# The expert stage in blocks of 32 tokens, four column strips on TensorE, one load of each expert

## The chip, the core and the metric

The kernel runs on one core of a Trainium2 chip. The metric is the device time in microseconds of one execution; three runs of the kernel before gave 2034.66, 2036.51 and 2037.81 us.

## The reference

Two layers over x (4 sequences of 128 tokens, 512 wide), with a context of 4 x 2048 tokens. Each layer is cross-attention, self-attention and a feed-forward part, each on a layer norm of x and added to it. What matters here is the last part, a mixture of eight experts; T = 512 tokens in all:

```python
gate_logits = x @ gate_w.T                      # 8 logits a token
gate_probs = softmax(gate_logits)
expert_idx = argmax(gate_probs)                 # one expert a token
expert_w = the probability of that expert
for e in range(8):
    ye = relu(x @ w1[e] + b1[e]) @ w2[e] + b2[e]   # 512 -> 2048 -> 512
    out = out + where(expert_idx == e, ye * expert_w, 0)
```

A token's output hangs on its own expert alone, so the kernels sort the tokens by expert and run each expert on its own tokens. Everything is fp32. The weights of one expert are 2 x 4.19 MB.

## The kernel before

Each engine has its own program, and semaphores order them. The expert stage stands at the end; all that comes before it is the same in both kernels but for the places named below.

**Routing.** TensorE makes the gate logits of the four sequences (`logits`). DVE finds the largest logit of each token and a one-hot row `oh`; TensorE counts with triangular and all-ones matrices (L1844, L1846) how many tokens of an expert stand before each token and how many each expert has. From this DVE works out in a chain of small operations (L1318 to L1346) how many blocks of 128 tokens each expert fills, the expert of each turn (`tab`) and each token's slot (`pos`). `dispatch` (L1354) compares slot numbers with `pos` and makes the 0/1 matrix `Dm` of one block. The normed rows z are split in a high part `zmh` (ACT, L838) and a low part `zml` (DVE, L1288), both in the type that TensorE multiplies in one pass.

**The loop.** It runs over blocks of 128 slots; the number of turns is read out of `tab` into registers. In a turn TensorE does: the first layer in four chunks of 512 hidden units (`up`, through `product` at L1383), with w1 as stationary operand and the 128 tokens moving; ACT adds b1 and takes relu on the way out (L850); four transposes of `Dm` (L1878); the second layer (`down`, L1873), hidden rows stationary and w2 moving, 512 columns; the gather of the next block (L1857 and L1858, 32 matmuls of 128 columns); and the mixing (L1891, L1892), which multiplies the result, split in `yh` and `yl`, with the transposed 0/1 matrix `DT` into the token order. DVE adds b2 (`ysb`, L1366), makes `yl` (L1368) and adds the mixed rows times the gate to x (L1371), for all four sequences in each turn.

**The weights.** SP loads w1 and w2 of the turn's expert in four chunks of 1 MB each (L487, L488), each once the second layer of the turn before has freed that chunk (`ring_free`), and b2 (L490). An expert with two blocks is loaded twice. SP starts this loop once `table` is ready.

**Column strips elsewhere.** At L1773 four heads of the cross-attention write to 32 partitions each of one PSUM bank, with a stationary operand of 32 columns; at L1393 the same form has 512 moving columns. L1749 uses four row strips.

## Time and profile before

| what | us |
|---|---|
| median of three runs | 2036.51 |
| profiled execution, whole | 2040.15 |
| profiled execution, span | 2038.0 |
| TensorE busy in the span | 1919.6 |
| mean granted clock of TensorE, share of full | 0.974 |

The span goes from the first to the last instruction of the profiled execution; 2.15 us of that execution lie outside it. fp32 matmuls stand as two records each, fp32r ones as one. A record's duration has a tail that lies under the next record, so the cost of one in a row of equals is the distance between starts.

### The profile page before, as it was taken

The numbers are of one execution on the slowest core, as the hardware profiler recorded it, in microseconds if no ns is written. First come the engines' busy times: TensorE is split into PE (matmuls) and PEld (weight loads), VectorE is DVE, ScalarE is ACT, GpSimd is POOL, SyncE is SP. The second block draws the span as 40 slices with busy tenths as digits, with TensorE's granted clock in tenths as the row PEclk, the third lists the DMA queues.
The fourth block names the chain that finished last, engine by engine and source line by source line (L and its number), as shares of the span: only waits on it lengthen the run. The fifth ranks groups of instructions, "written<-read, shape, count | busy, mean of one in ns | idle before, by whom it ended". The sixth has DMA issues, their size and how long they took to land.

```text
span 2038.0 us, 29893 instructions
## 1 busy us (share of the span) xinstructions
PE 1919.6 (94%) x12286; PEld 1402.8 (69%) x12286; DVE 886.5 (43%) x1994; ACT 803.9 (39%) x1280; POOL 89.7 (4%) x46
## 2 busy tenths in 40 slices
PE   6899999999999889898999999999999987999998
PEld 3576777777777647546768767767766486777776
DVE  6556456456465466530172063054155573121211
ACT  2234534534533615322284374275265351111111
POOL 0000000000000020002100200100200000000000
PEclk9999999999999989998999999999999997999999
DMA  3121121111112240010101100100120003876763
GB/s 141 41 83 47 42 83 47 43 61 69 42 42 73 84 166 1 1 62 21 42 2 43 42 1 24 61 1 22 42 104 24 2 1 130 285 265 240 270 235 125
DMA packets 79795, 158.39 MB, mean 78 GB/s; under 512 B 4928, under 2 KB 5056, under 8 KB 79680
## 3 DMA queue, kind: packets, MB, share of 16 engines
q1 hardware_dynamic: 79680, 156.76, 21.8%
q8 instruction: 84, 1.38, 0.3%
q14 instruction: 31, 0.25, 0.0%
HBM read 154.65 MB, written 2.10 MB: 77 GB/s over the span
## 4 chain that ended last, share of the span: by engine, by line
PE 81%; ACT 10%; DVE 6%; DVEq 1%; issue 1%; DMA 1%; POOL 0%; SPq 0%; ACTq 0%
PE ps L1383 15%; PE ps L1873 6%; PE ps L1758 4%; PE ps L1709 3%; PE ps L1710 3%; PE ps L1711 3%; PE ps L1527 3%; PE ps L1736 3%; PE ps L1499 3%; PE ps L1443 3%; ACT SM L790 3%; PE ps L1475 3%; PE ps L1445 3%; PE ps L1444 3%; PE ps L1737 3%; PE ps L1738 3%
## 5 line engine op out<-in xcount | busy, mean ns | idle before, releaser
L1240 DVE TENSOR_SCALAR_CACHE_REDUCE SM<-ps 128x512 f32<-128x512 f32 x256 | 164.7, 686 | 250.1 <-PE ps L1749 250.1
L1758 PEld LDWEIGHTS ps<-ident,SM 128*128 128x128 f32 x1024 | 110.4, 140 | 56.8 <-issue 30.9
L1383 PEld LDWEIGHTS ps<-xeT,w1r 128*128 128x128 f32 x1152 | 135.4, 195 | 11.7 <-issue 11.7
L1758 PE MATMUL ps<-ident,SM 128*128 128x128 f32 x1024 | 131.7, 278 | 10.3 <-ACT SM L797 9.0
L1383 PE MATMUL ps<-xeT,w1r 128*128 128x128 f32 x1152 | 137.8, 279 | 0.8 <-ACT xeT L844 0.8
L790 ACT ACTIVATE SM<-SM,nb 128x2048 f32<-128x2048 f32 x64 | 128.4, 2012 | 0.0
L1873 PE MATMUL ps<-w2r,hT 128*128 128x512 f32 x288 | 128.1, 592 | 0.0
L797 ACT ACTIVATE SM<-ps 128x512 f32<-128x512 f32 x176 | 94.5, 601 | 47.3 <-PE ps L1758 47.0
L850 ACT ACTIVATE hT<-ps,b1T 128x128 f32<-128x128 f32 x144 | 41.2, 368 | 180.0 <-PE ps L1383 180.0
L959 DVE SCALAR_TENSOR_TENSOR z<-ps,xrs,cK 128x512 f32<-128x512 f32 x64 | 48.0, 750 | 141.7 <-PE ps L1445 141.7
L997 DVE CUSTOM_DVE_ANT_0 SM<-ps,mbias 128x512 f32<-128x512 f32 x128 | 83.5, 687 | 36.7 <-PE ps L1499 35.2
L785 ACT ACTIVATE V<-ps 128x512 f32<-128x512 f32 x64 | 38.2, 597 | 149.4 <-PE ps L1738 148.6
L1366 DVE TENSOR_TENSOR ysb<-ps,b2r 128x512 f32<-128x512 f32 x9 | 6.2, 691 | 205.3 <-PE ps L1873 205.3
L620 ACT ACTIVATE V<-ps,xrs 128x512 f32<-128x512 f32 x64 | 43.8, 685 | 123.2 <-PE ps L1477 123.2
L638 ACT ACTIVATE SM<-ps 128x512 f32<-128x512 f32 (+1 forms) x128 | 58.2, 518 | 85.2 <-PE ps L1509 85.2
L1873 PEld LDWEIGHTS ps<-w2r,hT 128*128 128x128 f32 x288 | 52.7, 190 | 56.0 <-issue 56.0
L780 ACT ACTIVATE KTs<-ps 128x512 f32<-128x512 f32 x64 | 38.3, 598 | 122.8 <-PE ps L1711 122.8
L1383 PE MATMUL ps<-Wqkv,zT 128*128 128x512 f32 x192 | 85.3, 603 | 0.0
L609 ACT ACTIVATE ksq<-z 128x512 f32<-128x512 f32 x64 | 40.4, 631 | 111.4 <-DVE kss L963 76.1
L1509 PEld LDWEIGHTS ps<-ident,SM 128*128 128x128 f32 x544 | 61.1, 143 | 33.5 <-ACT SM L630 15.3
L1749 PE MATMUL ps<-KTs,QT 32*128 32x512 f32 x512 | 83.9, 639 | 0.0
L1509 PE MATMUL ps<-ident,SM 128*128 128x128 f32 x544 | 70.5, 285 | 10.0 <-ACT SM L630 8.8
(331 smaller groups left out, 4060.1 us busy)
## 6 DMA issues: line engine op xcount, KB each, us to landing
w1r<-in_L_ffn_w SPq DMA_DIRECT2D x36, 1024.0 KB, 5.2
w2r<-in_L_ffn_w SPq DMA_DIRECT2D x36, 1024.0 KB, 7.4
rowx<-in_ctx SPq DMA_DIRECT2D x16, 1024.0 KB, 7.5
xTa<-ctx_t SPq DMA_DIRECT2D x8, 1024.0 KB, 5.1
xT_o<-ctx_t SPq DMA_DIRECT2D x8, 1024.0 KB, 5.1
xT<-ctx_t SPq DMA_DIRECT2D x8, 1024.0 KB, 5.1
xT_odd<-ctx_t SPq DMA_DIRECT2D x8, 1024.0 KB, 5.2
Wqkv<-in_L_attn_W_qkv SPq DMA_DIRECT2D x1, 3072.0 KB, 13.7
```

What stands on the lines that cost most here:

```text
L790: act.activation(row, row, ACT.Exp, scale=HD ** -0.5, bias=nb1[:, g % 2, h:h + 1], accum_out=rs1[:, g * X1.hpg + h:g * X1.hpg + h + 1]).th ...
L797: act.activation(SM1[:, X1.half(b, g), h, q * 512:(q + 1) * 512], bank(turning(b, CT + n)), ACT.Copy).then_inc(xc["ev_a"], 1)
L997: dve.tensor_tensor_reduce(out=to, in0=src, in1=mbias[:, lo:hi], scale=1.0, scalar=-3.0e38, op0=ALU.add, op1=ALU.max, accum_out=pm0[:, h, ...
L1240: dve.tensor_scalar(SM1[:, X1.half(b, g), h, c * X1.CHUNK:(c + 1) * X1.CHUNK], bank(h), 1.0, None, ALU.mult, ALU.max, accum_out=pm[:, h, c ...
L1383: i = pe.matmul(dst, lhs(k), rhs(k), start=(k == 0), stop=(k == KT - 1))
L1443: pe.matmul(bank(n % 2), zh_[:, k, toks], WKh[:, k, :], start=(k == 0), stop=False)
L1444: pe.matmul(bank(n % 2), zh_[:, k, toks], WKl[:, k, :], start=False, stop=False)
L1445: m = pe.matmul(bank(n % 2), zl_[:, k, toks], WKh[:, k, :], start=False, stop=(k == KT - 1))
L1509: m = pe.transpose(ps[:, 4 + n % 3, j * P:(j + 1) * P], SM0[:, X0.half(b, g), h, lo + j * P:lo + (j + 1) * P], ident[:, :])
L1749: m = pe.matmul(bank(h), QT[strip, g, b * N:(b + 1) * N], KTs[strip, g, c * X1.CHUNK:(c + 1) * X1.CHUNK], start=True, stop=True)
L1758: m = pe.transpose(ps[:, turning(b, n), j * P:(j + 1) * P], SM1[:, X1.half(b, g), h, (4 * q + j) * P:(4 * q + j + 1) * P], ident[:, :])
L1873: i = pe.matmul(bank(4), hT[:, c % 2, f, :], w2r[:, c, f, :], start=(c == 0 and f == 0), stop=(c == CH - 1 and f == KT - 1))
```

## The change

The expert stage is rewritten; the rest stays.
- Blocks have 32 tokens. `TMAX` is 23 and the slot count `SL` 768. All slots are gathered ahead of the loop (`gather`, in a part of 256 and one of 512 columns) into `xeT`; ACT copies the 32 columns of a turn to `xe` (`next_rows`).
- In a turn the 32 tokens are the stationary operand and the weights move, 512 columns at a time, in four column strips. Strip j writes partitions 32j to 32j+31 of bank 4 for the first layer (hidden units of the chunks 4q + j) and of bank 6 for the second, where it holds a partial sum over its hidden units. DVE adds b1 (`hup`); four transposes turn the rows; ACT takes relu in two halves, and each half opens half of the second layer.
- The mixing matrix `DT` repeats the 32 slots four times, so that the mixing also adds the four partial sums; b2 is added in the first strip alone and is zero in the others. The mixing of a block (8 matmuls) stands after the first layer of the next block; banks 0 to 3 gather the sum of all blocks, x is updated once at the end, and each sequence is stored by itself.
- Each expert is loaded once into one of two buffers. Expert 0 and w1 of expert 1 are loaded ahead of the loop, w2 of expert 1 after the gather, expert e + 2 when the last block of e has freed w1, and then w2, and then the biases. The loop is one per expert, with bounds from `tab`.
- ACT makes `zmh` sequence by sequence inside the last layer norm; DVE makes `zml` in two parts. POOL makes more constants and clears `yh`, `yl` and `DT`.

```diff
-CH = F // 512
-TMAX = T // P + E - 1
+TB = 32
+CT4 = P // TB
+TMAX = T // TB + E - 1
+SL = (TMAX + 1) * TB
+SA = 256
...
+        w1b = (w1_first, w1_second)
+        w2b = ((w2_first[:, 0:CT4, :], w2_first[:, CT4:, :], w2_q2[:, :, :], w2_q3[:, :, :]),
+               tuple(w2_second[:, q * CT4:(q + 1) * CT4, :] for q in range(KT)))
+        b1r, b2r = QT[:, 0:2, :], QT[:, 2:4, :]
...
+            def up_weights(e):
+                for half in (0, 1):
+                    ks = slice(half * KT // 2, (half + 1) * KT // 2)
+                    sp.dma_start(w1b[e % 2][:, ks, :], w1[e, :, ks, :]).then_inc(es[f"w1_in{e % 2}{half}"], 16)
+            def down_weights(e):
+                for q in range(KT):
+                    sp.dma_start(w2b[e % 2][q], w2[e, :, q * CT4:(q + 1) * CT4, :]).then_inc(es[f"w2_in{e % 2}{q // 2}"], 16)
+            def biases(e):
+                for j in range(CT4):
+                    sp.dma_start(b1r[j * TB:(j + 1) * TB, e % 2, :], a["b1_rows"][e, j].rearrange("(o n) -> o n", o=1).partition_broadcast(TB)).then_inc(es[f"b_in{e % 2}"], 16)
+                sp.dma_start(b2r[0:TB, e % 2, :], a["L1_ffn_b2"][e, :].rearrange("(o n) -> o n", o=1).partition_broadcast(TB)).then_inc(es[f"b_in{e % 2}"], 16)
+            up_weights(0)
+            down_weights(0)
+            sp.wait_ge(ms["y_pe"], 2 * per["y_pe"])
+            up_weights(1)
+            sp.wait_ge(es["b_free"], 1)
+            biases(0)
+            biases(1)
+            sp.wait_ge(es["gather"], 2 + KT)
+            down_weights(1)
+            sp.wait_ge(es["table"], 1)
+            for e in range(2, E):
+                end = sp.value_load(tab[0:1, e - 2:e - 1], min_val=1, max_val=TMAX)
+                sp.wait_ge(es["up"], end)
+                up_weights(e)
+                sp.wait_ge(es["down"], end)
+                down_weights(e)
+                sp.wait_ge(es["y_out"], end)
+                biases(e)
+            for b in range(B):
+                sp.wait_ge(es["x_moe"], b + 1)
+                sp.dma_start(out[b], x[:, b, :]).then_inc(outs, 16)
+            sp.wait_ge(outs, B * 16)
...
+            def high_rows(b):
+                act.wait_ge(ln["z"], 4 * B + b + 1)
+                act.activation(zmh[:, b, :], z[:, b, :], ACT.Copy).then_inc(es["zh"], 1)
+            layer_norm(4, 4, lambda b: high_rows(b - 1) if b else None)
+            high_rows(B - 1)
             act.wait_ge(es["ex_in"], 1)
             act.activation(ex[:, :, :], ex[:, :, :], ACT.Exp).then_inc(es["ex_out"], 1)
+            act.wait_ge(es["gather"], 1)
+            for n in (0, 1):
+                act.activation(xeT[:, 0:SA // TB, 2 * n:2 * n + 2, :], bank(n).rearrange("p (k s i) -> p s k i", k=2, i=TB), ACT.Copy).then_inc(es["xg"], 1)
+            act.wait_ge(es["xg"], 2)
+            def next_rows(t):
+                act.activation(xe[:, :, :].rearrange("p k i -> p (k i)"), xeT[:, :, :, :].rearrange("p s k i -> p (s k i)")[:, bass.ds(t * P, P)], ACT.Copy).then_inc(es["xe"], 1)
+            next_rows(0)
+            for k in (0, 1):
+                act.wait_ge(es["gather"], 2 + k)
+                act.activation(xeT[:, SA // TB:, k, :], bank(4 + k).rearrange("p (s i) -> p s i", i=TB), ACT.Copy).then_inc(es["xg"], 1)
+            act.wait_ge(es["xg"], 4)
+            act.wait_ge(es["xg_d"], 3)
             act.wait_ge(es["table"], 1)
...
+            start, end = 0, act.value_load(tab[0:1, 0:1], min_val=1, max_val=TMAX)
+            for e in range(E):
+                after = act.value_load(tab[0:1, e + 1:e + 2], min_val=1, max_val=TMAX) if e + 1 < E else None
+                with act.Fori(start, end) as t:
+                    act.wait_ge(es["up"], t + 1)
+                    next_rows(t + 1)
+                    for n in (0, 1):
+                        act.wait_ge(es["tr"], t * 2 + n + 1)
+                        act.activation(hT[:, n * SA:(n + 1) * SA], ps[:, 5 + 2 * n, 0:SA], ACT.Relu).then_inc(es["h"], 1)
+                    act.wait_ge(es["y_out"], t + 1)
+                    act.activation(yh[:, :], ysb[:, :], ACT.Copy).then_inc(es["yh"], 1)
+                start, end = end, after
...
+            def low_rows(bs):
+                dve.wait_ge(es["zh"], bs.stop)
+                dve.tensor_tensor(zml[:, bs, :], z[:, bs, :], zmh[:, bs, :].bitcast(f32), ALU.subtract).then_inc(es["zl"], 1)
+            low_rows(slice(0, 3))
...
+            low_rows(slice(3, 4))
+            dve.wait_ge(es["logits"], 2)
+            rank = ps[:, 6, 0:B * E].rearrange("p (b e) -> p b e", b=B)
+            count = ps[:, 6, B * E:(B + 1) * E]
+            dve.tensor_tensor(over_limit[:, :, :], limit[:, :, :], count.unsqueeze(2).to_broadcast([P, E, T // TB]), ALU.is_lt)
+            dve.drain()
+            dve.tensor_reduce(nblk[:, :], over_limit[:, :, :], AX.X, ALU.add)
+            dve.drain()
+            dve.scalar_tensor_tensor(sums[:, :, :], nblk[:, :].unsqueeze(1).to_broadcast([P, 2 * E, E]), 1.0, tri[:, :, :], ALU.max, ALU.mult)
+            dve.drain()
+            dve.tensor_reduce(ends[:, :], sums[:, :, :], AX.X, ALU.add)
+            dve.drain()
+            dve.tensor_tensor(cand[:, :, :], rank, over(ends[:, E:2 * E]), ALU.add)
+            dve.tensor_copy(tab[:, :], ends[:, 0:E]).then_inc(es["table"], 1)
+            dve.drain()
+            dve.tensor_tensor(cand[:, :, :], cand[:, :, :], oh[:, 0:B, :].bitcast(f32), ALU.mult)
+            dve.drain()
+            dve.tensor_reduce(pos[:, :], cand[:, :, :], AX.X, ALU.add)
+            dve.drain()
+            for cols in (slice(0, SA), slice(SA, SL)):
+                for b in range(B):
+                    i = dve.tensor_scalar(Dm[:, b, cols], slots[:, cols], pos[:, b:b + 1], None, ALU.is_equal)
+                i.then_inc(es["dm"], 1)
+            for b in range(B):
+                i = dve.tensor_scalar(posrow[:, b * N:(b + 1) * N], ident[:, :], pos[:, b:b + 1], None, ALU.mult)
+            i.then_inc(es["dm"], 1)
             dve.wait_ge(es["ex_out"], 1)
             dve.tensor_reduce(gate[:, :], ex[:, :, :], AX.X, ALU.add)
             dve.drain()
...
+            dve.reciprocal(gate[:, :], gate[:, :])
+            dve.wait_ge(es["gather"], 4)
+            dve.tensor_copy(posrow[:, :], bank(3)).then_inc(es["xg_d"], 1)
+            for k in (2, 3):
+                dve.wait_ge(es["gather"], 3 + k)
+                dve.tensor_copy(xeT[:, SA // TB:, k, :], bank(4 + k).rearrange("p (s i) -> p s i", i=TB)).then_inc(es["xg_d"], 1)
+            dve.wait_ge(es["table"], 1)
             dve.drain()
...
+            start, end = 0, dve.value_load(tab[0:1, 0:1], min_val=1, max_val=TMAX)
+            for e in range(E):
+                after = dve.value_load(tab[0:1, e + 1:e + 2], min_val=1, max_val=TMAX) if e + 1 < E else None
+                dve.wait_ge(es[f"b_in{e % 2}"], (e // 2 + 1) * (CT4 + 1) * 16)
+                with dve.Fori(start, end) as t:
+                    dve.wait_ge(es["up"], t + 1)
+                    dve.tensor_tensor(hup[:, :], bank(4), b1r[:, e % 2, :], ALU.add).then_inc(es["hup"], 1)
+                    dve.wait_ge(es["down"], t + 1)
+                    dve.tensor_tensor(ysb[:, :], bank(6), b2r[:, e % 2, :], ALU.add).then_inc(es["y_out"], 1)
+                    dve.tensor_scalar(DT[:, :], posrow[:, :], slot[:, :], None, ALU.is_equal).then_inc(es["dt"], 1)
+                    dve.drain()
+                    dve.tensor_scalar(slot[:, :], slot[:, :], float(TB), None, ALU.add)
+                    dve.wait_ge(es["yh"], t + 2)
+                    dve.tensor_tensor(yl[:, :], ysb[:, :], yh[:, :].bitcast(f32), ALU.subtract).then_inc(es["yl"], 1)
+                    dve.drain()
+                start, end = end, after
+            for b in range(B):
+                dve.wait_ge(es["mixed"], b + 1)
+                dve.scalar_tensor_tensor(x[:, b, :], bank(b), gate[:, b:b + 1], x[:, b, :], ALU.mult, ALU.add).then_inc(es["x_moe"], 1)
...
+            def gather(o, k, cols):
+                for b in range(B):
+                    pe.matmul(o, zmh[:, b, k * P:(k + 1) * P], Dm[:, b, cols], start=(b == 0), stop=False)
+                    i = pe.matmul(o, zml[:, b, k * P:(k + 1) * P], Dm[:, b, cols], start=False, stop=(b == B - 1))
+                return i
+            pe.wait_ge(es["dm"], 1)
+            for k in range(KT):
+                i = gather(ps[:, k // 2, k % 2 * SA:(k % 2 + 1) * SA], k, slice(0, SA))
+            i.then_inc(es["gather"], 1)
+            pe.wait_ge(es["dm"], 2)
+            gather(bank(4), 0, slice(SA, SL)).then_inc(es["gather"], 1)
+            gather(bank(5), 1, slice(SA, SL)).then_inc(es["gather"], 1)
+            pe.wait_ge(es["dm"], 3)
+            pe.matmul(bank(3), ones[:, :].bitcast(f32), posrow[:, :], start=True, stop=True).then_inc(es["gather"], 1)
+            gather(bank(6), 2, slice(SA, SL)).then_inc(es["gather"], 1)
+            gather(bank(7), 3, slice(SA, SL)).then_inc(es["gather"], 1)
+            pe.wait_ge(es["yh"], 1)
+            pe.wait_ge(es["yl"], 1)
+            pe.wait_ge(es["dt"], 1)
+            pe.wait_ge(es["xg"], 4)
+            pe.wait_ge(es["xg_d"], 1)
+            def mix(b, y, start):
+                return pe.matmul(bank(b), DT[:, b * N:(b + 1) * N], y[:, :], start=start, stop=False)
+            for b in range(B):
+                mix(b, yh, True)
             pe.wait_ge(es["table"], 1)
...
+            pe.wait_ge(es["xg_d"], 2)
+            start, end = 0, pe.value_load(tab[0:1, 0:1], min_val=1, max_val=TMAX)
+            for e in range(E):
+                after = pe.value_load(tab[0:1, e + 1:e + 2], min_val=1, max_val=TMAX) if e + 1 < E else None
+                loads = (e // 2 + 1) * 16
+                w1v = w1b[e % 2][:, :, :].rearrange("p k (q j i) -> p k j q i", j=CT4, i=P)
+                with pe.Fori(start, end) as t:
+                    pe.wait_ge(es["xe"], t + 1)
+                    for k in range(KT):
+                        if k % 2 == 0:
+                            pe.wait_ge(es[f"w1_in{e % 2}{k // 2}"], loads)
+                        for j in range(CT4):
+                            i = pe.matmul(ps[j * TB:(j + 1) * TB, 4, :], xe[:, k, :], w1v[:, k, j], start=(k == 0), stop=(k == KT - 1))
+                    i.then_inc(es["up"], 1)
+                    pe.wait_ge(es["yh"], t + 1)
+                    pe.wait_ge(es["dt"], t + 1)
                     for b in range(B):
...
+                        mix(b, yh, False)
+                    pe.wait_ge(es["yl"], t + 1)
+                    for b in range(B):
+                        mix(b, yl, False)
+                    pe.wait_ge(es["hup"], t + 1)
+                    for q in range(KT):
+                        i = pe.transpose(ps[:, 5 + q // 2 * 2, q % 2 * P:(q % 2 + 1) * P], hup[:, q * P:(q + 1) * P], ident[:, :])
+                        if q % 2:
+                            i.then_inc(es["tr"], 1)
+                    for q in range(KT):
+                        if q % 2 == 0:
+                            pe.wait_ge(es["h"], t * 2 + q // 2 + 1)
+                        if q % 2 == 0:
+                            pe.wait_ge(es[f"w2_in{e % 2}{q // 2}"], 2 * loads)
+                        for j in range(CT4):
+                            f = CT4 * q + j
+                            i = pe.matmul(ps[j * TB:(j + 1) * TB, 6, :], hT[:, f * TB:(f + 1) * TB], w2b[e % 2][q][:, j, :], start=(q == 0), stop=(q == KT - 1))
+                    i.then_inc(es["down"], 1)
+                start, end = end, after
+            pe.wait_ge(es["yh"], start + 1)
+            pe.wait_ge(es["dt"], start + 1)
+            pe.wait_ge(es["yl"], start + 1)
+            for b in range(B):
+                mix(b, yh, False)
+                pe.matmul(bank(b), DT[:, b * N:(b + 1) * N], yl[:, :], start=False, stop=True).then_inc(es["mixed"], 1)
...
```

## Rows read from the trace of the kernel before

**Rows 1.** The page, parts 1 and 2: busy time by engine; GB/s moved in 40 slices.
```profile
PE 1919.6 (94%) x12286; PEld 1402.8 (69%) x12286; DVE 886.5 (43%) x1994; ACT 803.9 (39%) x1280; POOL 89.7 (4%) x46
...
GB/s 141 41 83 47 42 83 47 43 61 69 42 42 73 84 166 1 1 62 21 42 2 43 42 1 24 61 1 22 42 104 24 2 1 130 285 265 240 270 235 125
```

**Rows 2.** Groups of matmuls by shape, 1640 to 2038 us; columns as in the page's part 5.
```profile
L1383 PE MATMUL ps<-xeT,w1r 128*128 128x128 f32 x1152 | 137.8, 279 | 0.8 <-ACT xeT L844 0.8
L1873 PE MATMUL ps<-w2r,hT 128*128 128x512 f32 x288 | 128.1, 592 | 0.0
L1857 PE MATMUL ps<-Dm,zmh 128*128 128x128 f32 x160 | 42.4, 309 | 7.8 <-DVE Dm L1354 7.8
```

**Rows 3.** The chain of waits, 1756 to 1796 us: start, us, what.
```profile
1757.73 0.23 PE ps L1891
...
1758.84 3.69 PE ps L1383 x32
...
1793.04 2.99 PE ps L1383 x26
```

**Rows 4.** Timeline, all engines, 1690 to 1770 us: start, us, engine, line, operation, records.
```profile
1697.50 1.91 PE L1383 MATMUL ps<-gwT,zT 128*128 128x8 f32 x16
...
1702.34 0.18 DVE L1291 COPY lg<-ps 128x32 f32<-128x32 f32 x1
...
1713.12 0.88 DVE L1354 TENSOR_SCALAR Dm<-slots,pos 128x128 fp32r<-128x128 f32 x4 [1.01 <-issue]
...
1714.14 0.45 PE L1857 MATMUL ps<-Dm,zmh 128*128 128x128 f32 x1 [7.78 <-DVE Dm L1354]
...
1721.96 6.37 PE L1383 MATMUL ps<-xeT,w1r 128*128 128x128 f32 x32 [0.77 <-ACT xeT L844]
```

**Rows 5.** Timeline of TensorE around two places with strips.
```profile
1037.64 1.08 PE L1773 MATMUL ps<-SM,V 128*32 128x128 f32 x32
...
1311.11 1.14 PE L1749 MATMUL ps<-KTs,QT 32*128 32x512 f32 x8
1312.18 0.50 PE L1736 MATMUL ps<-WVh,zh 128*128 128x512 f32 x1
```

**Rows 6.** Timeline of TensorE at the program's start.
```profile
14.61 3.64 PE L1393 MATMUL ps<-SM,KT 128*32 128x512 f32 x16 [14.61 <-DMA SM<-in_L_xattn_Wkv]
18.18 3.19 PE L1398 MATMUL ps<-KT 128*128 128x512 f32 x4
21.20 1.88 PE L1400 MATMUL ps<-KT 128*128 128x512 f32 x4
22.92 1.91 PE L1378 MATMUL ps<-ident,z 128*128 128x128 f32 x16
```

**Rows 7.** Busy time by stretch, with granted clock, DMA share and GB/s at the end.
```profile
922.00:926.00 4.00, 0.00 (x0) 0.00 (x0) 0.00 (x0) 0.06 (x1) 3.86 (x1) 0.50 0.00 0
...
929.00:932.00 3.00, 3.00 (x8) 2.31 (x7) 0.00 (x0) 0.00 (x0) 0.00 (x0) 0.50 0.00 0
...
1716.00:1726.00 10.00, 9.23 (x44) 9.05 (x44) 0.00 (x0) 0.60 (x1) 0.00 (x0) 0.50 1.04 388
...
1726.00:1728.00 2.00, 2.00 (x14) 2.00 (x14) 0.00 (x0) 0.00 (x0) 0.00 (x0) 0.68 1.03 379
```

**Rows 8.** The chain of waits, 1650 to 2038 us, at four transposes.
```profile
1671.79 0.67 PE ps L1645 x4
1672.49 0.61 ACT PTm L737
```

**Rows 9.** Timeline, all engines, end of the program.
```profile
2026.72 0.69 DVE L1366 TENSOR_TENSOR ysb<-ps,b2r 128x512 f32<-128x512 f32 x1 [22.82 <-PE ps L1873]
...
2028.11 0.69 DVE L1368 TENSOR_TENSOR yl<-ysb,yh 128x512 fp32r<-128x512 f32 x1 [0.70 <-ACT yh L853]
...
2030.66 2.73 DVE L1371 SCALAR_TENSOR_TENSOR x<-ps,gate,x 128x512 f32<-128x512 f32 x4 [1.86 <-PE ps L1892]
...
2033.42 0.39 SPq L492 DMA_DIRECT2D out_x<-x  x1
```

More of the change, by code:

```diff
@@ L840, in _ @@
             act.activation(ex[:, :, :], ex[:, :, :], ACT.Exp).then_inc(es["ex_out"], 1)
-            act.wait_ge(es["table"], 1)
-            blocks = act.value_load(tab[0:1, TMAX:TMAX + 1], min_val=1, max_val=TMAX)
-            act.wait_ge(es["gather"], 1)
-            act.activation(xeT[:, :, :], bank(0).rearrange("p (k n) -> p k n", k=KT), ACT.Copy).then_inc(es["xe"], 1)
-            with act.Fori(0, blocks) as t:
-                e = act.value_load(tab[0:1, bass.ds(t, 1)], min_val=0, max_val=E - 1)
-                for c in range(CH):
-                    act.wait_ge(es["up"], t * CH + c + 1)
-                    for f in range(KT):
-                        act.activation(hT[:, c % 2, f, :], ps[:, 2 + c % 2, f * P:(f + 1) * P], ACT.Relu,
-                                       bias=b1T[:, bass.ds(e * FT + (c * KT + f), 1)]).then_inc(es["h"], 1)
-                act.wait_ge(es["y_out"], t + 2)
-                act.activation(yh[:, :], ysb[:, :], ACT.Copy).then_inc(es["yh"], 1)
-                act.wait_ge(es["gather"], t + 2)
-                act.activation(xeT[:, :, :], bank(0).rearrange("p (k n) -> p k n", k=KT), ACT.Copy).then_inc(es["xe"], 1)
+            act.wait_ge(es["gather"], 1)
@@ L1324, in _ @@
-            dve.drain()
-            dve.tensor_copy(last[:, :], nblk[:, :])
-            for j in range(1, E):
-                dve.drain()
-                dve.tensor_tensor(last[:, j:j + 1], last[:, j:j + 1], last[:, j - 1:j], ALU.add)
-            dve.drain()
-            dve.tensor_tensor(first[:, :], last[:, :], nblk[:, :], ALU.subtract)
-            dve.tensor_tensor(cmpt[:, :, :], last[:, :].unsqueeze(1).to_broadcast([P, TMAX, E]), turns[:, :].unsqueeze(2).to_broadcast([P, TMAX, E]), ALU.is_le)
@@ L1846, in _ @@
                 i = pe.matmul(o[:, (j + 1) * E:].rearrange("p (b e) -> p b e", e=E), ones[:, :], oh[:, j:j + 1, :].to_broadcast([P, B - j, E]), start=False, stop=(j == B - 1))
-            i.then_inc(es["ranks"], 1)
-            pe.wait_ge(es["table"], 1)
-            blocks = pe.value_load(tab[0:1, TMAX:TMAX + 1], min_val=1, max_val=TMAX)
-            pe.wait_ge(es["zl"], 1)
-            def gather():
-                for k in range(KT):
-                    o = ps[:, 0, k * P:(k + 1) * P]
-                    for b in range(B):
-                        pe.matmul(o, zmh[:, b, k * P:(k + 1) * P], Dm[:, b, :], start=(b == 0), stop=False)
-                        i = pe.matmul(o, zml[:, b, k * P:(k + 1) * P], Dm[:, b, :], start=False, stop=(b == B - 1))
-                i.then_inc(es["gather"], 1)
```

197 lines of the change are left out of this document (61 added, 136 removed).

## The prediction

> **What bounds the kernel now.** I read the page first: one core, TensorE busy 94% of the span of 2038.0 us [rows 1]. Then the groups by line from 1640 us on, the expert stage. Its two large products are the first layer (L1383 with w1r: 1152 records, 137.8 us) and the second (L1873: 288 records, 128.1 us); gathering tokens costs another 42.4 us at L1857 [rows 2] and L1858 runs in step with it. The chain of waits shows the loop running on TensorE alone: a turn starts at 1758.84 and the next at 1793.04 [rows 3], so 34.2 us a turn. The first turn starts at 1721.96 [rows 4]; 1152 records at 128 a turn mean nine turns, and 9 x 34.2 = 308 us end at 2030. Weights move at 388 GB/s while the queue is full [rows 7], so the 8.39 MB of an expert need 21.6 us of 34.2: TensorE bounds the loop and the loads hide.
>
> Nine turns for eight experts fit the routing. The reference, computed on the given inputs, sends 67, 33, 6, 92, 20, 151, 101 and 42 tokens to the experts; blocks of 128 give 1+1+1+1+1+2+1+1 = 9. Blocks of 32 give 3+2+1+3+1+5+4+2 = 21. TensorE pays for a whole block of 128 even for six tokens.
>
> **One turn of 32 tokens.** Each product now has 16 matmuls of 512 columns, the 32 tokens stationary, four of them in four column strips. fp32 makes two records of each, so there are 32 records, in 8 rounds of four if the strips run side by side. Do they? The trace has column strips twice. At L1773, 32 records of 128 columns take 1.08 us with their tail, 0.135 a round of four at most [rows 5]. Plain 128-column records cost 137.8 / 1152 = 0.12 us each [rows 2]. So four cost about one. At L1393, 16 records of 512 columns fill 14.61 to 18.18, or 0.89 a round; but the plain records after it run at 0.76 (four in 3.02 us) and only from 21.20 on at 0.43 (four in 1.72) [rows 6]. That stretch ran at the slow level of the clock, and a round of four again costs about one record. I take 0.43 a round: 3.43 us a product, 6.86 for both, against 15.3 + 14.2 now (the groups of rows 2 by nine).
>
> Rest of the turn, in TensorE's order:
> - Mixing the block before: 8 matmuls of 512 columns in one pass. Now they cost 0.23 us each in the chain [rows 3]: 1.84 us. The DVE's bias addition to hup (0.69 us, as ysb has it [rows 9]) lies under them.
> - Four transposes, relu in halves. The nearest rows: four transposes 0.67 us to the end, ACT starts 0.03 later and takes 0.61 for 512 columns [rows 8]. In halves only the first stands on the path: 0.45 + 0.03 + about 0.40 + 0.04 = 0.92 us; all of the second is under the first half of the second product (1.7 us). Bounds 0.6 and 1.4.
> - Two changes between strips and whole array, 0.1 us each: the row strips of L1749 start at 1311.11 and the next product at 1312.18, 1.07 us where two rounds need 0.86 [rows 5].
> Sum: 6.86 + 1.84 + 0.92 + 0.2 = 9.8 us; 21 turns are 206 us. Not on this path: ysb 0.69, yh 0.63, the 0/1 matrix DT (512 columns, at most four times the 0.22 us of a Dm of 128 [rows 4]), yl 0.69. They end some 2.6 us after the second product, under the 3.43 us of the next first product [rows 9]; 0.8 us slower and they would show. The gather is gone from the loop (42.4 us at L1857 are ten gathers [rows 2], L1858 within the same time). next_rows, a small ACT copy, lies beside the product too.
>
> **Register loads.** Each expert starts with a value read out of tab on PE, ACT and DVE. On DVE one cost 1.01 us of "issue" [rows 4]. On PE seven fall between experts, partly under queued matmuls: 0 to 7 us, I take 3.5.
>
> **Routing ahead of the loop.** Before: logits end at 1699.4, first gather at 1714.14 after 7.78 us of waiting for DVE, loop at 1721.96 [rows 4]. zmh and three quarters of zml move ahead of the logits (the DVE had not read them until 1702.34): -2.7 us. The chain of small DVE operations from counts to positions shrinks from over 20 to about ten: the 7.8 us become about 3.9, with four 256-wide Dm rows in it (0.88 us for four of 128, so 1.3, at most 1.8). Ranks in one pass: -0.7. First gather near 1706.8. It gathers all 768 slots now: 32 matmuls of 256 columns and 32 of 512, and one broadcast. The clock came back about 13 us after the restart at 1714.14, in the course of 1726 to 1728 [rows 4, 7]; the same 13 us lead to 1720 here. So 32 x 0.21 = 6.8 us (half of 0.43, for half the columns), then 16 x 0.43 = 6.9 (0.23 at half the clock, less its overhead), then 0.9 + 16 x 0.23 = 4.6, and 1 us of eviction and first mixing: loop at 1726.5, 4.5 later than before. Bounds 1722 and 1733. The mixing of empty rows ahead of the loop (four matmuls) is in that 1 us. POOL's new memsets and iotas run while the projection ends and I cost them at nothing; late, they would delay the first Dm.
>
> **Weights.** Now each expert is loaded once: 8 x 8.39 = 67 MB for 75.5. Expert 0 and the first layer of expert 1 come before the loop (nothing else is on the queue then), the second layer of 1 in its first 11 us. Expert e+2 may load only when e is done with the buffer, w1 after its last first product, w2 after its last second; then five small bias DMAs, behind the weights. DVE waits for these before it adds to hup. One load is 21.6 + 0.8 us. With times from the loop's start: w(2) is issued at 2 x 9.8 + 3.4 = 23, done 45.5; w(3) follows at once, done 68, bias landed about 69.5. Expert 3 starts after six turns and two or three register reads at 60.3 (experts 0, 1 and 2 have only six blocks); its transposes could start at 65.7 and start near 70.2: 4.5 us lost. w(4) ends at 90; w(5) then, landed at 114; expert 5 starts at 106 after the one block of expert 4, wants its transposes at 111.4 and gets them at 115: 3.6 us lost. Experts 6 and 7 load under five and four blocks. So 8 us of waiting. In both waits TensorE idles. Where it stood idle from 922 to 926 the clock was at half in the gap and still from 929 to 932, with TensorE busy all of those 3 us [rows 7]: 1.5 us lost there, up to 3 with the busy time before. For two waits of like length I take 3 in all (0 to 6).
> The Trainium skill (TensorE: Matmul & The Clock Gate, HAM oscillation) says that a matmul loop which waits on DMAs in every tile can fall back to the slow level each time; the row of 922 to 926 agrees for one such gap, and by that rule both waits would pay, which stays inside the 0 to 6.
>
> **End.** The last second product ends about 2026.6, 0.1 before ysb starts; from there to the end are 11.4 us [rows 9]. Then: yl is done 2.25 us on, as now; mixing 0.4 until the first bank is done, 0.2 of handing over, x 2.73, and a last store of 256 KB for 1 MB (4.6 us from 2033.42; I take 3.5): 9.1.
>
> **Sum.** 1726.5 + 206 + 3.5 + 8 + 3 + 9.1 = 1956 us, 82 less than the span. The profiled execution took 2040.15 us, 2.15 outside the span, and was 3.6 above the median of the runs, 2036.5; 2036.5 - 82 = 1954.6, so **1955**. Its own range 1946 to 1970 (routing -4/+6, register loads +-3.5, turn -0.2/+0.4 times 21, partly taken back by the waits).
>
> **Rivals.**
> - A, nothing waits: loads hide (bias lands early enough), register reads hide. 1956 - 14.5 = 1941 span, 1940 measured. For it: the margins are 4.5 and 3.6 us only. Against: both one-block experts stand right before a many-block one.
> - B, loads bound longer: the new DMAs run at 285 GB/s, the highest mean of a slice on the page [rows 1], not 388; 29.4 us each. Then w(2) to w(5) run back to back from 23, expert 5 can go on at 143, ends at 189, expert 6 at 228, expert 7 at 248: 1726.5 + 248 + 9.1 = 1984, 1982 measured. Against: those means are of a queue that stood idle between turns.
> - C, every round of strips pays like the row strips: 1.07 us for two rounds, 0.53 each, 4.28 a product. Turn 11.5, 21 x 1.7 = 36 more, of which the longer turns take back the 8 us of waits: 1984, 1982 measured. For it: L1749 has it; against: L1773's eight rounds hold 1.08 us together, so it is a cost of starting, not of a round. The Trainium skill (same page, Measured speedup vs the span model) gives 3.07x for four row strips and 2.38x for three column strips at 512 columns; by 3.07 a product would take 4.5 us, the turn 11.9 and the time about 1990. The trace's L1773 rows speak for nearly 4x.
> - D, slower than before: two strips at a time, not four, once 512-column fp32 streams run at full clock with DMAs beside them (that combination is in no row: L1773 is 128 wide, L1393 slow). 6.9 us a product, turn 16.6, 349 us and all loads hidden: 1726.5 + 349 + 3.5 + 9.1 = 2088, 2086 measured. It decides from a turn of 14.2 us on, where 21 turns eat the whole gain.
>
> **Chances.** Forecast 0.61, A 0.13, B 0.11, C 0.12, D 0.03. The range 1938 to 1985 leaves out D and the tails of B and C. From no change, a measurement of this kernel tells 0.2%, 4 us: faster 0.96, same 0.01, slower 0.03.
>
> **What would show it.** In the profile after: 672 records a product (21 x 32), rounds of four 0.43 us apart; up starts 9.8 us apart inside an expert; DVE's hup waiting for a bias DMA at the first block of experts 3 and 5 and nowhere else; clock at half in or after those two waits; the loop's start between 1722 and 1733; 67 MB of expert weights. A pitch of 0.85 a round, or a hup wait at each expert, makes the prediction wrong.

## The result and the profile after

The changed kernel takes 1954.75 us, median of four runs (1950.85 to 1962.3), where the kernel before takes 2037.03 on the same count of runs. The ratio is 0.9602 (95% interval 0.9572 to 0.9632): 82 us less, where 82 were forecast. The profiled execution has a span of 1952.7 us against 2038.0, and 1956 in the sum of the prediction. That the total fits is partly luck: four terms of the sum were off, by +9.4, +3.5, -8.8 and -0.6 us (forecast less measured), and they nearly cancel. Of the 85.3 us between the two spans 78.7 lie in the loop, which took 304.6 us before (1721.96 to 2026.6) and takes 225.9 now; 4.8 lie ahead of it and 1.7 behind it.

First the chain of waits of the changed kernel, from the start of the loop; columns are start, us and what. These lines answer to the turn of [rows 3].

```profile
1716.24 0.91 PE ps L1938 x4
1717.15 3.61 PE ps L1954 x32
1720.75 2.05 PE ps L1938 x8
1722.81 0.23 PE ps L1965 x2
1723.06 0.39 ACT hT L922
...
1723.50 3.64 PE ps L1975 x32
1727.14 3.43 PE ps L1954 x32
...
1736.95 3.43 PE ps L1954 x32
...
1746.76 3.43 PE ps L1954 x32
```

L1954 is the first product, L1938 the mixing, L1965 the transposes, L922 relu, L1975 the second product. A product of 32 records takes 3.43 us, 0.43 a round of four strips. The turn is 9.81 us (1727.14 to 1736.95), and it does not grow where expert 1 begins, at 1746.76: the register read between two experts costs nothing. Turn for turn the old 34.2 us for 128 slots stand against 9.81 for 32: 0.27 us a slot before, 0.31 now. A slot costs more than it did, and the loop gains only because it pays for fewer of them, 672 and no longer 1152.

Next the groups of waits, 1716 to 1953 us: who waited for what, us in total, times, longest.

```profile
DVE hup L1427 <- PE ps L1954: 28.2, 19, 3.8
DVE hup L1427 <- DMA QT<-in_L_ffn_b: 21.2, 2, 12.1
...
PE ps L1965 <- DVE hup L1427: 16.0, 2, 9.6
...
PE ps L1975 <- ACT hT L922: 4.8, 19, 0.3
```

Of 21 bias additions 19 wait for the product, as they should, and two wait for a DMA. TensorE in turn stands idle 16.0 us in two places. The chain around the first of them, the first block of expert 3:

```profile
1772.56 3.69 PE ps L1975 x32
1776.27 0.70 DVE ysb L1429
1776.97 1.88 SPq L508
...
1780.41 9.90 DMA QT<-in_L_ffn_b
...
1790.50 0.70 DVE hup L1427
...
1791.24 0.70 PE ps L1965 x2
1791.97 0.39 ACT hT L922
```

The last bias DMA is issued at 1780.41 and is in by 1790.4. The timeline of TensorE shows what follows the wait, with the idle time in brackets:

```profile
1791.24 1.11 PE L1965 MATMUL ps<-ident,hup 128*128 128x128 f32 x4 [9.57 <-DVE hup L1427]
...
1792.40 4.89 PE L1975 MATMUL ps<-w_second,hT 128*32 128x512 f32 x32
```

The second product takes 4.89 us with its tail where it takes 3.64 elsewhere, and the busy times by stretch say why (busy time and records of PE, PEld, DVE, ACT and POOL; the last three numbers are granted clock, DMA share and GB/s):

```profile
1785.00:1795.00 10.00, 3.71 (x20) 1.34 (x24) 0.69 (x1) 0.77 (x2) 0.00 (x0) 0.50 1.04 365
1836.00:1842.00 6.00, 3.31 (x16) 1.31 (x20) 0.69 (x1) 0.77 (x2) 0.00 (x0) 0.50 1.00 399
1850.00:1880.00 30.00, 29.23 (x234) 12.17 (x232) 7.88 (x15) 4.80 (x12) 0.00 (x0) 1.00 0.31 100
```

In both waits the clock falls to half and stays there for a while after. The loop runs from 1717.15 to 1943.0, when the last second product ends: 225.9 us, of which 21 x 9.81 = 206.0 are turns and 19.8 the two waits with their clock. The Trainium skill (TensorE: Matmul & The Clock Gate, HAM oscillation) has this pattern for a matmul loop that waits for DMAs; both waits here agree, with a granted clock of 0.50 in 1785 to 1795 and in 1836 to 1842.

### The profile page after: what moved, and what is told of

Its sections match the earlier page's. It is cut to its first block, busy times and chain, and to the rows that moved or that the text cites. A ratio compares the mean times of both kernels' runs of the same rounds, so it can differ in the third digit from the quotient of the medians.

```text
span 1952.7 us, 29264 instructions
## 1 busy us (share of the span) xinstructions
PE 1819.5 (93%) x12083; PEld 1257.1 (64%) x12083; DVE 895.2 (46%) x1989; ACT 787.8 (40%) x1208; POOL 94.1 (5%) x58
## 3 DMA queue, kind: packets, MB, share of 16 engines
q1 hardware_dynamic: 63440, 148.57, 21.2%
## 4 chain that ended last, share of the span: by engine, by line
PE 79%; ACT 10%; DVE 6%; DMA 2%; DVEq 1%; issue 1%; SPq 1%; POOL 0%; ACTq 0%
PE ps L1451 9%; PE ps L1826 4%; PE ps L1975 4%; PE ps L1595 3%; PE ps L1777 3%; PE ps L1954 3%; PE ps L1543 3%; PE ps L1779 3%; PE ps L1778 3%; PE ps L1567 3%; PE ps L1804 3%; PE ps L1511 3%; ACT SM L845 3%; PE ps L1545 3%; PE ps L1513 3%; PE ps L1512 3%
## 5 line engine op out<-in xcount | busy, mean ns | idle before, releaser
L1826 PE MATMUL ps<-ident,SM 128*128 128x128 f32 x1024 | 131.7, 278 | 10.3 <-ACT SM L852 9.0
L1320 DVE COPY SM<-ps 128x512 f32<-128x512 f32 x80 | 55.1, 688 | 56.7 <-PE ps L1826 56.6
L1567 PE MATMUL ps<-KT,QT 64*128 64x512 f32 x256 | 67.9, 640 | 10.3 <-DVE SM L1065 10.3
L1429 DVE TENSOR_TENSOR ysb<-ps,QT 128x512 f32<-128x512 f32 x21 | 14.5, 692 | 120.6 <-PE ps L1975 120.6
L1446 PE MATMUL ps<-ident,z 128*128 128x128 f32 x400 | 54.5, 279 | 15.7 <-DVE z L1161 11.6
L685 ACT ACTIVATE SM<-SM,nb 128x2176 f32<-128x2176 f32 x32 | 67.4, 2105 | 0.0
L1841 PE MATMUL ps<-SM,V 128*32 128x128 f32 x2048 | 66.7, 275 | 0.0
## 6 DMA issues: line engine op xcount, KB each, us to landing
w_second<-in_L_ffn_w SPq DMA_DIRECT2D x8, 2048.0 KB, 12.2
```

The costliest lines, as they stand in the source:

```text
L685: act.activation(r, r, ACT.Exp, scale=8.0, bias=nb0[:, g % 2, h:h + 1], accum_out=rs0[:, g * X0.hpg + h:g * X0.hpg + h + 1]).then_inc(xc[" ...
L1567: m = pe.matmul(bank(X0.pair(g, k) * 2 + h, hi - lo), QT[strip, g, b * N:(b + 1) * N], key, start=True, stop=True)
L1826: m = pe.transpose(ps[:, turning(b, n), j * P:(j + 1) * P], SM1[:, X1.half(b, g), h, (4 * q + j) * P:(4 * q + j + 1) * P], ident[:, :])
L1841: m = pe.matmul(ps[h * HD:(h + 1) * HD, 7, g * N:(g + 1) * N], V1[:, kt, col:col + HD], SM1[:, X1.half(b, g), h, kt * P:(kt + 1) * P], sta ...
```

## The experiments

Each run that was timed more than once is compared with the kernel before on the same chip. e1 is the changed kernel again. e1 to e4 ran on one chip, e5 to e8, e9 with e10, and e11 on three others; the kernel before had medians of 2036.2 to 2037.8 us on the four, so a difference from e1 across chips is uncertain by 1 to 2 us beside the intervals of the table.

| run | median us | ratio to before, 95% | turn | idle at loads |
|---|---|---|---|---|
| e1 changed kernel again | 1955.04 | 0.9600 (0.9584-0.9617) | 9.81 | 9.8 + 6.3 |
| e2 biases ahead of w2 | 1951.72 | 0.9579 (0.9563-0.9595) | 9.81 | 9.4 in four and 2.0 in two |
| e3 mixing split | 1952.37 | 0.9582 (0.9566-0.9598) | 9.50 | 11.5 + 8.2 |
| e4 other order of experts | 1936.88 | 0.9515 (0.9495-0.9535) | 9.81 | 0 |
| e5 next load held back | 1962.33 | 0.9638 (0.9616-0.9661) | 9.81 | 2.7 + 8.0 + 9.8 |
| e6 relu in one piece | 1960.67 | 0.9619 (0.9603-0.9635) | 10.31 | 7.7 + 5.6 |
| e7 mixing after the second product | 1997.06 | 0.9799 (0.9782-0.9815) | 12.53 | 1.8 + 3.1 |
| e8 one strip | 2368.37 (one run) | 1.16 | 30.4 | 0 |
| e9 e4 and e3 | 1929.52 | 0.9474 (0.9462-0.9487) | 9.50 | 0 |
| e10 e4, e3 and e2 | 1927.05 | 0.9462 (0.9450-0.9475) | 9.50 | 0 |
| e11 gather in 128 columns | 1966.08 | 0.9649 (0.9633-0.9665) | 9.81 | 9.6 + 6.8 |

### e1: the changed kernel again

> The changed kernel once more, unaltered, as the base for the other runs of this chip. Every theory expects about 1954.8 us (1949 to 1962), a turn of 9.81 us, and DVE's hup waiting twice for the bias DMAs, 12.1 and 9.1 us.

1955.04 us, and the two waits of hup 12.3 and 8.9 us (21.2 together). Everything repeats.

### e2: are the biases late, or the loads?

```diff
                 sp.wait_ge(es["down"], end)
-                down_weights(e)
                 sp.wait_ge(es["y_out"], end)
                 biases(e)
+                down_weights(e)
```

> The five bias DMAs of a later expert are issued ahead of its w2, not behind it. Theory: hup waits in vain for the bias alone, which lands last; moved ahead it lands some 15 us earlier, the wait for it is gone, and what stays is the wait of the second product for the two halves of w2, 1 to 3 us for each of the two experts: the 19.7 us lost at the loads become 4 to 8, the time 1941 (1938 to 1945). Rival: the loads themselves are late, and the order of the DMAs in one load changes nothing but the place of the wait: hup no longer waits, the second product waits as long, 1952 to 1955.

1951.72 us, 3.3 less than e1, and the two intervals of the ratio overlap. My theory asked for 14 and fell. The rival is the nearer one: its range of 1952 to 1955 begins 0.3 us above what came. It too had one thing wrong, that the second product would wait as long as hup had. The groups of waits of e2:

```profile
PE ps L1975 <- DMA w_second<-in_L_ffn_w: 9.4, 4, 2.9
...
PE ps L1954 <- DMA w_second<-in_L_ffn_w: 2.0, 2, 1.4
```

hup waits for no DMA any more; the second product waits for its weights in four places, the first product in two. The last part of w2 of expert 3 lands at 1795.7, 73.5 us after this run's loop start at 1722.2; in the changed kernel the bias landed 73.3 us after its own. So whatever goes last in a load lands at the same time. TensorE idles 11.4 us for 16.0, and the loop is 221.6 us instead of 225.9. The chain of e2 shows what the order gains:

```profile
1795.80 1.92 PE ps L1975 x16
```

When the last part of w2 lands, only half of the second product is left to do in that turn. In the changed kernel the bias addition, the transposes, relu and the whole second product stand behind the last landing.

### e3: where the relu gap can be filled

```diff
                     for b in range(B):
                         mix(b, yh, False)
-                    pe.wait_ge(es["yl"], t + 1)
-                    for b in range(B):
-                        mix(b, yl, False)
                     pe.wait_ge(es["hup"], t + 1)
                     for q in range(KT):
                         i = pe.transpose(...)
                         ...
+                    pe.wait_ge(es["yl"], t + 1)
+                    for b in range(B):
+                        mix(b, yl, False)
```

> The four matmuls of the mixing with yl stand behind the four transposes, not ahead of them. Theory: TensorE stands idle 0.47 us a turn from the last transpose to the first half of relu; the four matmuls (0.92 us) fill that, the turn falls from 9.81 to 9.35 us, 21 turns give 9.7 us, of which the load waits take back about 3 (the blocks pass faster, the loads do not): 1948. Rival: hup is not ready after four matmuls of mixing (0.1 + 0.92 us against 0.88 of DVE), the transposes wait in its place, and the turn stays at 9.7 to 9.8: 1953 to 1956.

The chain of waits of e3, one turn:

```profile
1730.85 3.43 PE ps L1954 x32
1734.28 1.13 PE ps L1938 x4
1735.41 0.44 PE ps L1962 x4
1735.85 0.93 PE ps L1938 x4
1736.78 3.57 PE ps L1975 x32
```

ACT and DVE are off the chain: TensorE runs through and the turn is 9.50 us. That is 0.31 less, not the 0.46 expected, since the idle piece was only about 0.25 us a turn (4.8 us in 19 turns above); the other 0.06 is the second product's piece of the chain, 3.57 for 3.64. 21 x 0.31 = 6.5 us, but the medians of e3 and e1 are only 2.7 apart, with intervals that overlap, and the loops take 224.6 and 225.9 us: the two idle times grew from 16.0 to 19.7 us, the first product waits 1.1 us more for its weights, and the clock was lower for longer. A faster turn only ran up sooner against loads that did not move. The time lies between the theory's 1948 and the rival's 1953 to 1956. Of the theory the direction and the give-back were right, both sizes were off; of the rival the wait of the transposes did not come.

### e4: the order of the experts

```diff
+ORDER = (2, 0, 1, 3, 5, 6, 7, 4)
...
-w1[e, :, ks, :]
+w1[own[e], :, ks, :]
```

with w2, both biases and the rows of the gate taken in the same order.

> The experts are taken in the order 2, 0, 1, 3, 5, 6, 7, 4 (gate, weights and biases alike), so the blocks per expert are 1, 3, 2, 3, 5, 4, 2, 1: no expert with one block lies between two others whose buffers it should cover. The work is the same. Theory: the waits come from a load of 22 to 27 us that has one block of 9.8 us to hide under; now every load has at least two blocks and the halves around them, no hup waits, 19.7 us go: 1935 (1932 to 1940). Rival: each load costs a few us at any place (its bias or its first use), then the waits move to other experts and the time stays within 5 us of 1954.8.

1936.88 us, 18.2 less than e1; no instruction of the loop waits for a DMA, and TensorE has no idle time over 1.5 us between the start of the loop at 1716.9 and the last second product at 1923.2, 206.3 us or 21 x 9.82. The work and the loads are the same, so the 19.8 us, but for 0.2, were the two loads that had one block of 9.8 us to hide under.

### e5: is the tail of a load made by the next load?

```diff
                 sp.wait_ge(es["up"], end)
+                if e > 2:
+                    sp.wait_ge(es[f"b_in{(e - 1) % 2}"], ((e - 1) // 2 + 1) * (CT4 + 1) * 16)
                 up_weights(e)
```

> SP issues no load of an expert before the biases of the expert before it have landed; the rest as in the changed kernel. Open is why the bias of expert 3 lands 73.3 us after the loop's start and not 69.5. Theory: its last packets share the sixteen engines with the first packets of the next load, issued 9 us before; held back, the next load leaves the queue to them and they land at 69 to 71, the first wait of hup shrinks by 2 to 4 us (12.1 to about 9), while each later load starts some 2 us later, so the second wait stays: 1951 to 1955. Rival: a load with its tail takes 25 us by itself, whatever follows; the landing stays within 1 us of 73.3 and the second wait grows by 2 to 4: 1956 to 1961.

1962.33 us, slower by 7.3 than e1. The theory is out, since no wait shrank: hup waits 15.0 us at expert 3 and 13.1 at expert 5, for 12.1 and 9.1.

```profile
DVE hup L1429 <- DMA QT<-in_L_ffn_b: 28.1, 2, 15.0
```

The rival had the direction, but its numbers were too small as well. The bias of expert 3 lands 76.1 us after the loop's start (1716.6) and not within 1 us of 73.3, as its own load was held back too, and the time is 1.3 us above the range of 1956 to 1961. Alone on the queue, the load of expert 3 is issued at 1766.26 and its last bias lands at 1792.7, 26.4 us; that of expert 5 from 1818.01 to 1844.4, 26.4 again. Busy times by stretch of e5 show the shape of one load:

```profile
1766.00:1768.00 2.00, 2.00 (x24) 0.65 (x20) 1.84 (x4) 0.63 (x1) 0.00 (x0) 1.00 0.36 66
1768.00:1778.00 10.00, 9.12 (x72) 3.51 (x64) 2.62 (x5) 1.60 (x4) 0.00 (x0) 1.00 0.98 409
1778.00:1788.00 10.00, 5.58 (x24) 2.41 (x24) 0.00 (x0) 0.31 (x1) 0.00 (x0) 0.81 1.04 385
1788.00:1793.00 5.00, 0.00 (x0) 0.00 (x0) 0.16 (x1) 0.00 (x0) 0.00 (x0) 0.50 0.49 133
```

Two us of running up, twenty at 409 and 385 GB/s, and five at 133 for the end and the biases. In the changed kernel two loads took 50.0 us (issue at 1740.44, landing at 1790.4) and not 52.8, as each next load is issued before the thin end of the one before it is over.

### e6: relu in one piece

```diff
-                    for n in (0, 1):
-                        act.wait_ge(es["tr"], t * 2 + n + 1)
-                        act.activation(hT[:, n * SA:(n + 1) * SA], ps[:, 5 + 2 * n, 0:SA], ACT.Relu).then_inc(es["h"], 1)
+                    act.wait_ge(es["tr"], t * 2 + 2)
+                    act.activation(hT[:, :], bank(5), ACT.Relu).then_inc(es["h"], 2)
```

The four transposes write one bank there and signal once, at the end.

> Relu in one piece of 512 columns after all four transposes, which write one bank. Theory: transposes to the end 0.67, handing over 0.03, relu 0.61 and 0.04, 1.35 us in place of 0.92, so the turn is 10.2 to 10.3 us, 21 turns cost 9 us more and the load waits give back some 3: 1961 (1957 to 1965). Rival: the halves brought nothing, as the second half and its semaphore stand on the path as well; the turn stays at 9.8 and the time at 1955.

1960.67 us against 1961 expected. The chain of e6 has this between the mixing and the second product:

```profile
1737.59 0.45 PE ps L1964 x4
...
1738.12 0.61 ACT hT L921
...
1738.78 3.64 PE ps L1973 x32
```

All four transposes and 0.61 us of relu, where the changed kernel has two and 0.39: the turn is 10.31 us, 0.50 more, 10.5 in 21 turns. The time rose by 5.6 (e6 less e1), near the sum that was expected. That the load waits gave the difference back is not shown: the profile is of the slowest of the five executions, 1969.47 us. In it the two idle times shrank from 16.0 to 13.3 us, but TensorE ran longer at the low clock around them, and its loop of 236.2 us is 10.3 longer than in e1.

### e7: the mixing where it covers nothing

```diff
                     i.then_inc(es["up"], 1)
-                    pe.wait_ge(es["yh"], t + 1)
-                    pe.wait_ge(es["dt"], t + 1)
-                    for b in range(B):
-                        mix(b, yh, False)
-                    pe.wait_ge(es["yl"], t + 1)
-                    for b in range(B):
-                        mix(b, yl, False)
                     pe.wait_ge(es["hup"], t + 1)
...
                     i.then_inc(es["down"], 1)
+                    pe.wait_ge(es["yh"], t + 2)
+                    pe.wait_ge(es["dt"], t + 2)
+                    for b in range(B):
+                        mix(b, yh, False)
+                    pe.wait_ge(es["yl"], t + 2)
+                    for b in range(B):
+                        mix(b, yl, False)
```

> The mixing of a block stands right after its own second product, not behind the first product of the next block; the last block is mixed once more at the end, so it counts twice in the output. Theory: the mixing is cover for DVE's bias addition, and the next first product is cover for ysb, yh and yl. Without them the turn is 3.43 + 0.1 + 0.9 (hup) + 0.9 + 3.43 + 0.1 + 2.4 (until yl) + 0.9 = 12.2 us; the load waits go, since blocks pass more slowly than the loads: 1717 + 21 x 12.2 + 10 = 1983 span, 1985 (1975 to 1995). Rival: DVE and ACT lie mostly beside TensorE anyhow; the turn is under 11 us and the time under 1965.

1997.06 us, 42 more than e1 and 12 more than the theory's sum. Its turn in the chain:

```profile
1731.76 3.61 PE ps L1954 x32
...
1735.40 0.70 DVE hup L1427
...
1736.14 0.45 PE ps L1958 x2
...
1736.62 0.39 ACT hT L922
...
1737.06 3.68 PE ps L1968 x32
...
1740.76 0.70 DVE ysb L1429
1741.49 0.64 ACT yh L924
...
1742.17 2.12 PE ps L1938 x8
```

12.53 us for the 12.2 worked out; 21 x 0.3 are 7 us of the miss, which also takes the time 2 us beyond the range of 1975 to 1995. The rest is that the load waits did not go altogether: hup still waits 13.4 us for biases in two places, and the two turns with a wait take 13.5 and 17.6 us, 6.0 more than two others. So the place of the mixing is worth 2.7 us a turn, five times what the halves of relu are; 21 of them are 57 us, and with longer turns over the loads the waits cost 6.0 us for 19.8, which gives 14 back.

### e8: all matmuls in one strip

```diff
-i = pe.matmul(ps[j * TB:(j + 1) * TB, 4, :], xe[:, k, :], w1v[:, k, j], start=(k == 0), stop=(k == KT - 1))
+i = pe.matmul(ps[0:TB, 4, :], xe[:, k, :], w1v[:, k, j], start=(k == 0 and j == 0), stop=(k == KT - 1 and j == CT4 - 1))
```

and likewise for the second product.

> All matmuls of both products go to the first strip, one after the other, with the same columns and weights; the sums then add the four strips' parts, so the output is not the reference's. Theory: the strips run side by side and are worth nearly a factor of four: each product 16 x 0.86 = 13.7 us, the turn 30.3 us, 21 turns 636 us, no load waits, 2365 us (2340 to 2390), slower than the kernel before by 16%. Rival: the strips share the array at half speed, so one strip alone gives a turn under 20 us and a time under 2150.

2368.37 us in one run, 2365 expected. The chain of e8:

```profile
1749.61 13.73 PE ps L1954 x32
1763.34 2.04 PE ps L1938 x8
...
1766.07 13.92 PE ps L1975 x32
```

13.73 us for a product, 3.43 with four strips: the factor is 4.0, at a granted clock of 1.00 in both. No DMA runs beside the two products shown; a later one, from 1810.38 on, has a DMA share of 0.88 beside it and takes 13.73 us as well. This kernel leaves out the separate sums of the strips and was run once; as a price it says that blocks of 32 tokens without strips would have lost 332 us. The rule that I had weighed from the Trainium skill (TensorE: Matmul & The Clock Gate, Measured speedup vs the span model: 3.07x for four row strips) does not fit these products, where eight rounds follow one another; the measurement decides.

### e9 and e10: the better kernels

e9 has the edits of e4 and e3 together, e10 those of e4, e3 and e2:

```diff
+ORDER = (2, 0, 1, 3, 5, 6, 7, 4)
...
-                    pe.wait_ge(es["yl"], t + 1)
-                    for b in range(B):
-                        mix(b, yl, False)
                     pe.wait_ge(es["hup"], t + 1)
...
+                    pe.wait_ge(es["yl"], t + 1)
+                    for b in range(B):
+                        mix(b, yl, False)
```

> The order of experts of e4 and the split mixing of e3 together. Theory: e3's gain of 0.31 us a turn (9.50 for 9.81) was taken back by the loads, and here no load is late, so all 21 turns give it: 6.5 us under e4's 1936.9, 1930 (1927 to 1933), with at most 1 us of waiting at the fourth expert, whose load of 26 us just fits. Rival: the shorter turns bring load waits back at two or three experts, the gain is lost as in e3, 1934 to 1938.

> As e9, and the biases ahead of w2 as in e2. Theory: with no load late the order inside a load is worth nothing, or the 1 us of waiting that e9 may have: 1929 to 1931, within 1 us of e9. Rival: holding w2 back until y_out lets the second product wait, 1933 or more.

1929.52 and 1927.05 us. In both the loop takes 199.7 us (1718.7 to 1918.4 and 1716.9 to 1916.6) and nothing in it waits for a DMA, so here the 0.31 us a turn arrive in full: the loop is 6.6 us shorter than that of e4, and the median of e9 is 7.4 lower. The loops of e9 and e10 are alike to 0.1 us, so the 2.5 us between their medians, which put e10 2 us under its expected range, are not shown to be the order of the biases; they lie ahead of the loop as far as the two profiles tell. Either kernel beats the changed one by 25 us or more. The order of experts is chosen for these tokens, though; other inputs would want another.

### e11: what kept the clock low before

```diff
-                i = gather(ps[:, k // 2, k % 2 * SA:(k % 2 + 1) * SA], k, slice(0, SA))
+                for c in (0, P):
+                    i = gather(ps[:, k // 2, k % 2 * SA + c:k % 2 * SA + c + P], k, slice(c, c + P))
```

> The first part of the gather in 64 matmuls of 128 columns, as the kernel before has them, in place of 32 of 256. Open is why the clock came back 4 to 6 us after the gather began in every run of the changed kernel and 13 us after it in the kernel before. Theory: it is the shape of the matmuls; with 128 columns the clock stays at half for all of the first part (64 x 0.21 = 13.7 us from its start) and comes back at or after its end, the loop starts some 10 us after 1717, the time is 1963 (1960 to 1968). Rival: it is the earlier start or the shorter idle time ahead of the gather; the clock comes back 4 to 6 us after it as in the other runs, the part costs about 3 us more, 1958.

1966.08 us, 11 more than e1. Busy times by stretch, first of e11, then of the changed kernel:

```profile
1704.00:1708.00 4.00, 4.00 (x20) 4.00 (x20) 2.20 (x9) 0.00 (x0) 0.00 (x0) 0.50 0.43 96
...
1716.00:1720.00 4.00, 4.00 (x14) 3.48 (x14) 0.00 (x0) 1.40 (x3) 0.00 (x0) 0.50 0.00 0
1720.00:1724.00 4.00, 4.00 (x14) 2.88 (x13) 0.00 (x0) 1.20 (x2) 0.00 (x0) 0.83 0.00 0
```

```profile
1702.00:1706.00 4.00, 3.77 (x18) 3.81 (x19) 2.72 (x11) 0.00 (x0) 0.00 (x0) 0.50 0.50 110
1706.00:1708.00 2.00, 2.00 (x17) 2.00 (x17) 0.00 (x0) 0.00 (x0) 0.00 (x0) 0.94 0.04 8
1708.00:1717.00 9.00, 9.00 (x39) 6.85 (x37) 2.08 (x3) 2.59 (x5) 0.00 (x0) 1.00 0.00 0
```

The gather of e11 starts at 1703.71 after 3.66 us of idling, the idle time of e1 as well, and TensorE is busy throughout; yet the clock comes back only in the course of 1720 to 1724, after the 64 narrow matmuls have ended at 1717.4 and about four us into those of 512 columns. With 256 columns it comes back about four us after the gather began. The idle time and the data are the same, so the cut of the matmuls makes the difference. The first part takes 64 x 0.21 = 13.7 us and not 5.7, and from the start of the gather to the loop it is 24.8 us, where e1 has 15.0.

The two runs show no more than that. In the kernel before, the clock came back in the course of 1726 to 1728 while TensorE was in its first product, fp32 matmuls of 128 columns too [rows 4, 7]; those of the gather are of one pass.

## Why the prediction was right, and where it was not

| step | forecast | measured |
|---|---|---|
| end of the logits | 1699.4 | 1695.5 |
| to the first gather | 7.4 | 6.7 |
| gather and eviction | 19.7 | 14.9 |
| loop starts at | 1726.5 | 1717.15 |
| 21 turns | 206 | 206.0 |
| register reads | 3.5 | 0 |
| waits for loads and their clock | 8 + 3 | 19.8 |
| end | 9.1 | 9.7 |
| span | 1956 | 1952.7 |

- **The turn** was right: 9.8 us, and its reasons were tested (strips in e8, cover in e7, halves in e6). Inside it small terms were off and cancel: the mixing takes 2.05 with its switch for 1.94, the transposes and relu 0.69 for 0.92, the second product 3.64 for 3.53.
- **The start of the loop** missed, and lay outside the bounds of 1722 to 1733. 3.9 us of it cannot be put down to the change: the logits end at 1695.5 here, 1699.4 in the profile before, and anywhere from 1694.6 to 1700 in the other profiles of the changed kernel and its variants. 0.7 is the routing. 4.8 us are the step "the same 13 us lead to 1720 here"; 0.4 of these is a slip, as the terms of that step add up to 1726.1 and not 1726.5. I carried the return of the clock over as a time, from 128-column matmuls in [rows 4, 7]; in this kernel the gather has 256 columns and the clock was back four us into it, while in e11, with the 128 columns of the kernel before, it was not back within 13.7.
- **Register reads** were costed at 3.5 from a DVE row with nothing queued [rows 4]. On TensorE the seven lie under queued matmuls and cost nothing to be seen: the turn that ends where expert 1 begins is 9.81 us like the others.
- **The waits for loads** had the right mechanism, the right two experts and the right engine, and e4 confirms the cause by removing it. The term mis-sized is the load, "21.6 + 0.8 us" and 1.5 to the landing: 26.4 alone and 25.0 in a pair (e5). I had the rate of a full queue [rows 7] and none of the running up and the thin end. Over two loads this is 3.8 us at expert 3 (bias in at 73.3 after the loop's start for 69.5), and at expert 5 the chain is later again, as its own load waits for the late blocks of expert 3: w2 of expert 5 is issued from 1816.98 on, 99.8 us after the loop's start, and its bias lands at 120.5 for the 114 forecast. The idle time at expert 3 is 9.6 us for 4.5: 3.8 are the later landing, and 1.2 are the register reads that did not delay TensorE on its way there. The clock I had at 3 us for both, and 19.8 less the 16.0 of idling is 3.8. The gap of 922 to 926 that it was taken from is a wait for POOL, not for a DMA [rows 7]; the clock fell in both kinds.
- **Rivals.** A (no waits) did not come. e4 is its case: a span of 1932.1 for the 1941 worked out, and the 9 between them are the earlier start of the loop. B's slower loads came in part: 26.4 us, between my 22.4 and B's 29.4, though not by B's reason, since the queue moved 385 to 409 GB/s and not 285. C (0.53 us a round) and D (two strips at a time) are ruled out by 32 records in 3.43 us, 0.43 a round.

## What to carry to other kernels

When a loop gets faster than the load it hides, look for the single step with the least work under it, not at the mean: here 21 turns of 9.8 us hide six loads of 26 us easily in sum, and two steps of one turn each still cost 20 us, which a mere reordering gave back. A gain inside the turn is worth little until that is done (e3: 1.3 us of the loop for 6.5; e9: all of it). And when work is moved under another engine's latency, price the cover first: the place of the mixing was worth 42 us, the halving of relu 5.6.

## What the runs showed of the hardware that was not expected

- Column strips of 32 with 512 fp32 columns take as long for four strips as for one alone: 32 records take 3.43 us against 13.73 in one strip, 0.43 a round of four and 0.43 a record (e8).
- TensorE's clock stayed at half through 13.7 us of unbroken one-pass matmuls of 128 columns (e11) and came back about 4 us into those of 256 columns (the changed kernel). In the kernel before it came back during fp32 matmuls of 128 columns [rows 4, 7]. What decides it was not separated.
- A load of 8.7 MB in eleven DMAs takes 26.4 us alone, of which about 20 run at 385 to 409 GB/s (e5).
